# Scattered additions ordered only at a change of expert, and the experts' work in three parts instead of two

## What was changed

- Two counters instead of one tell of landed additions, one for even and one for odd slot tiles. Addition t waits for t-2 always, and for t-1 only where its slot tile has another expert than t-1. A table `turn` (16 or 0), worked out with the positions, is read into a register for it.
- The parts are 24, 24 and 16 tiles. `place` runs the chain of position finding for two parts instead of one; the scatter of part p+1 runs during part p, about 5/4 times as fast as the pairs of slot tiles would need; the pass-through terms are spread over the first two parts.
- A part now touches at most two sequences, not three, so a slot row has 262 numbers, not 264.

```diff
--- before.py
+++ after.py
@@ -54,7 +54,7 @@
 FC = F // P
 
 
-PARTS = [24, 40]
+PARTS = [24, 24, 16]
 FIRST = [sum(PARTS[:p]) for p in range(len(PARTS))]
 NPARTS = len(PARTS)
 NTH = NT // 2
...
@@ -63,13 +63,14 @@
 EARLY = 2 * (NB - PARTS[0] // TPB - 3)
 NFILL = 12
 ZR = [-(-(n + 2) // NFILL) for n in SLOTS]
-NBP = 3
+NBP = 2
 CE = C + 2 + 2 * NBP
 TRASH = [FIRST[1] * P, 0]
+NTRASH = len(TRASH)
 BATCHES = [list(range(FIRST[p] // TT, (FIRST[p] + PARTS[p] - 1) // TT + 1)) for p in range(NPARTS)]
 FLIGHT = 3
-ZGROUPS = NT // TPB
-ZFIRST = PARTS[0] // TPB + 1
+ZTO = [(FIRST[p] + PARTS[p]) // TPB for p in range(1, NPARTS)] + [NT // TPB]
+ZFROM = [PARTS[0] // TPB + 1] + ZTO[:-1]
 part_of = [p for p, n in enumerate(PARTS) for _ in range(n)]
 BIG = 1e30
 
...
@@ -176,6 +177,7 @@
             r["zero"] = c2.enter_context(nc.sbuf_tensor("zerof", [P, 2, NT], F32))
             r["eid"] = c2.enter_context(nc.sbuf_tensor("eid", [P, NPARTS, HT], I32))
             r["eidf"] = c2.enter_context(nc.sbuf_tensor("eidf", [P, NPARTS, HT], F32))
+            r["turn"] = c2.enter_context(nc.sbuf_tensor("turn", [P, NPARTS, HT], I32))
             r["npair"] = c2.enter_context(nc.sbuf_tensor("npair", [P, NPARTS, 1], I32))
             for n, w in {"tri": P, "ones": P, "iota_e": ET, "iota_t": HT, "spare": NT}.items():
                 r[n] = c2.enter_context(nc.sbuf_tensor(n, [P, w], F32))
...
@@ -1121,7 +1123,7 @@
 
         self.p, self.n, self.t0 = p, n, FIRST[p]
         self.at = slice(self.t0, self.t0 + n)
-        self.dif = sb("dif", [P, n])
+        self.dif, self.next = sb("dif", [P, n]), sb("next", [P, SLOTS[p] + 1])
         self.idxf, self.oh, self.ohs = sb("idxf", [P, n, 2]), sb("oh", [P, 2, n, ET]), sb("ohs", [P, n, E])
         self.cum, self.rank = sb("cum", [P, 2, n, E]), sb("rank", [P, n, E])
         self.cnt, self.cnt_i, self.base, self.tend = sb("cnt", [P, E]), sb("cnt_i", [P, E], I32), sb("base", [P, E]), sb("tend", [P, E])
...
@@ -1166,8 +1168,8 @@
     def counts(self, pe, r, bank):
 
         ohs, w = self.ohs[:, :, :].rearrange("p t e -> p (t e)"), self.n * E
-        pe.matmul(bank[0][:, 0:w], r["tri"][:, :], ohs, start=True, stop=True)
-        return pe.matmul(bank[1][:, 0:w], r["ones"][:, :], ohs, start=True, stop=True)
+        pe.matmul(bank[:, 0:w], r["tri"][:, :], ohs, start=True, stop=True)
+        return pe.matmul(bank[:, 256:256 + w], r["ones"][:, :], ohs, start=True, stop=True)
 
     def ranks(self, dve, s, r, bank):
 
...
@@ -1175,8 +1177,8 @@
         cum, rank, cnt, base, tend = self.cum, self.rank, self.cnt, self.base, self.tend
         for c in range(2):
             s.mark(dve.tensor_reduce(r["zero"][:, c, self.at], self.oh[:, c, :, E:ET], AX_X, ALU.add))
-        s.mark(dve.tensor_copy(rank[:, :, :], bank[0][:, 0:w]))
-        s.link(dve.tensor_copy(cum[:, 0, :, :], bank[1][:, 0:w]))
+        s.mark(dve.tensor_copy(rank[:, :, :], bank[:, 0:w]))
+        s.link(dve.tensor_copy(cum[:, 0, :, :], bank[:, 256:256 + w]))
         s.link(dve.tensor_tensor(rank[:, :, :], rank[:, :, :], cum[:, 0, :, :], ALU.subtract))
         src, sh = 0, 1
         while sh < n:
...
@@ -1211,6 +1213,8 @@
         ht = SLOTS[p] + 2
         s.link(dve.tensor_tensor(self.cmp[:, :, :], wide(tend[:, None, :], 1, ht), wide(r["iota_t"][:, 0:ht, None], 2, E), ALU.is_le))
         s.link(dve.tensor_reduce(self.eidf[:, :], self.cmp[:, :, :], AX_X, ALU.add))
+        s.link(dve.tensor_tensor(self.next[:, :], self.eidf[:, 1:ht], self.eidf[:, 0:ht - 1], ALU.not_equal))
+        s.mark(dve.tensor_scalar(r["turn"][:, p, 1:ht], self.next[:, :], 16.0, None, ALU.mult))
         s.link(dve.tensor_scalar(self.eidf[:, :], self.eidf[:, :], float(E - 1), None, ALU.min))
         s.mark(dve.tensor_copy(r["eid"][:, p, 0:ht], self.eidf[:, :]))
         s.link(dve.tensor_copy(r["eidf"][:, p, 0:ht], self.eidf[:, :]))
...
@@ -1265,7 +1269,7 @@
         ext_zero = sem("ez")
         CONSTS = ["tri", "ones", "iota_e", "iota_t", "spare"]
         LAST0 = PARTS[0] // TPB - 1
-        bank = [ps[:, 7, 0:256], ps[:, 7, 256:512]]
+        bank = ps[:, 7, :]
 
         with nc.Block() as block:
             @block.sync
...
@@ -1486,14 +1490,14 @@
         def sem(name):
             return ctx.enter_context(nc.semaphore("l_" + name))
 
-        chain = Chain(ctx, nc, 1, PARTS[1])
+        chains = [Chain(ctx, nc, p, PARTS[p]) for p in range(1, NPARTS)]
         w_in = sb("w_in", [P, 2, 2, FC * C])
         step, w_dif, w_sig, oh_done, cnt_mm, pos_done, tr_done, tr_copy, z_done = (
             sem(n) for n in ("step", "dif", "sig", "oh", "cnt", "pos", "tr", "trc", "z"))
         w_ld = [[sem(f"w{m}{q}") for q in range(2)] for m in range(2)]
         z_st = [sem(f"zst{q}") for q in range(2)]
         ov = out.rearrange("b (n j p) c -> (b n) p j c", p=P, j=TPB)
-        banks = [ps[:, 0, :], ps[:, 1, :]]
+        ZFIRST = ZFROM[0]
 
         with nc.Block() as block:
             @block.sync
...
@@ -1515,8 +1519,9 @@
 
             @block.tensor
             def _(pe):
-                pe.wait_ge(oh_done, 1)
-                chain.counts(pe, r, banks).then_inc(cnt_mm, 1)
+                pe.wait_ge(oh_done, NPARTS - 1)
+                for i, chain in enumerate(chains):
+                    chain.counts(pe, r, ps[:, i, :]).then_inc(cnt_mm, 1)
                 for e in range(E):
                     for half in range(4):
                         m, h, n = half // 2, half % 2, 4 * e + half
...
@@ -1532,8 +1537,9 @@
 
             @block.scalar
             def _(act):
-                act.wait_ge(w_dif, 1)
-                chain.shares(act, r, w_sig)
+                for i, chain in enumerate(chains):
+                    act.wait_ge(w_dif, i + 1)
+                    chain.shares(act, r, w_sig)
                 for e in range(E):
                     for half in range(4):
                         m, h = half // 2, half % 2
...
@@ -1544,19 +1550,22 @@
             @block.vector
             def _(dve):
                 s = Steps(dve, step)
-                chain.difference(dve, r, w_dif)
-                chain.chosen(dve, s, r)
-                dve.nop().then_inc(oh_done, 1)
+                for chain in chains:
+                    chain.difference(dve, r, w_dif)
+                for chain in chains:
+                    chain.chosen(dve, s, r)
+                    dve.nop().then_inc(oh_done, 1)
                 for n in range(2):
                     zero_terms(dve, k, r, zb, n, 0, z_done, z_st)
-                dve.wait_ge(cnt_mm, 1)
-                chain.ranks(dve, s, r, banks)
-                dve.wait_ge(w_sig, 1)
-                chain.extras(dve, s, r)
-                for n in range(2, 4):
-                    zero_terms(dve, k, r, zb, n, 0, z_done, z_st)
-                chain.positions(dve, s, r, pos_done)
-                for n in range(4, ZFIRST):
+                for i, chain in enumerate(chains):
+                    dve.wait_ge(cnt_mm, i + 1)
+                    chain.ranks(dve, s, r, ps[:, i, :])
+                    dve.wait_ge(w_sig, i + 1)
+                    chain.extras(dve, s, r)
+                    for n in range(2 + 2 * i, 4 + 2 * i):
+                        zero_terms(dve, k, r, zb, n, 0, z_done, z_st)
+                    chain.positions(dve, s, r, pos_done)
+                for n in range(2 * NPARTS, ZFIRST):
                     zero_terms(dve, k, r, zb, n, 0, z_done, z_st)
 
             @block.gpsimd
...
@@ -1594,14 +1603,16 @@
         hit, part, share = sb("hit", [P, 2, 2]), sb("part", [P, 2, NBP]), sb("share", [P, 2, NBP])
         idx = sb("idx", [P, SLOTS[half] + 2], I32)
         x_ld = [sem(f"x{j}") for j in range(2)]
-        tx_done, xt_done, w1_done, up_done, silu_done, down_done, y_done, meta_done, add_done, step = (
-            sem(n) for n in ("tx", "xt", "w1", "up", "silu", "down", "y", "meta", "add", "step"))
+        tx_done, xt_done, w1_done, up_done, silu_done, down_done, y_done, meta_done, step = (
+            sem(n) for n in ("tx", "xt", "w1", "up", "silu", "down", "y", "meta", "step"))
+        add_done = [sem(f"add{q}") for q in range(2)]
         px, ph, py = ps[:, 0, :], ps[:, 1:3, :], ps[:, 3:5, :]
         xv = d[f"slot_x{half}"][0:HT * P, :].rearrange("(n p) c -> n p c", p=P)
         rows = out.rearrange("b t c -> (b t) c")
         ov = out.rearrange("b (n j p) c -> (b n) p j c", p=P, j=TPB)
-        later = list(range(FIRST[1], NT)) if half == 0 else []
-        terms = list(range(ZFIRST, ZGROUPS)) if half == 0 else []
+        later = list(range(FIRST[half + 1], FIRST[half + 1] + PARTS[half + 1])) if half + 1 < NPARTS else []
+        terms = list(range(ZFROM[half], ZTO[half])) if later else []
+        due = [min(len(later), (i + 1) * len(later) * 5 // (NPAIR * 4)) for i in range(NPAIR)]
         scat = [sem(f"scat{q}") for q in range(FLIGHT)]
         z_done, z_st = sem("z"), [sem(f"zst{q}") for q in range(2)]
         META = 5 + nb
...
@@ -1725,7 +1736,7 @@
                 def weigh(t, q):
```

(37 more changed lines are left out.)

## What the kernel has to compute

```python
def _L0_ffn_ref(x, gate_w, expert_bias, w1, w2):
    logits = jnp.einsum('btd,ed->bte', x, gate_w) + expert_bias
    topk_logits, topk_idx = jax.lax.top_k(logits, TOP_K)          # TOP_K = 2
    topk_w = jax.nn.softmax(topk_logits, axis=-1)
    onehot = jax.nn.one_hot(topk_idx, E_TOT, dtype=x.dtype)       # E_TOT = 12
    w = jnp.einsum('btk,btke->bte', topk_w, onehot)
    w_ffn = w[..., :E_FFN]                                        # E_FFN = 8
    w_zero = jnp.sum(w[..., E_FFN:], axis=-1)
    h = jax.nn.silu(jnp.einsum('btd,efd->btef', x, w1))
    y = jnp.einsum('btef,edf->bted', h, w2)
    return jnp.einsum('bte,bted->btd', w_ffn, y) + w_zero[..., None] * x
...
h = _layernorm(x, axis=-1) * (1 + cb) + sb
x = x + gb * _L0_ffn_ref(h, ...)
```

## The kernel as it stood

| what | value |
|---|---|
| time, median of 3 runs | 2913.83 us (2911.63 to 2914.03) |
| the profiled execution | 2909.35 us, span 2907.5 us |
| PE busy | 2549.4 us (88%) |
| DVE busy | 1947.1 us (67%) |
| ACT busy | 1660.9 us (57%) |
| POOL busy | 740.5 us (25%) |
| accumulating scatters (L1750) | 118, from 2271.3 to 2899.8 us |

### Its profile

How to read it: one execution, slowest core, us unless ns; L and a number is a source line. 1 busy time by engine, 2 the same in 40 slices (tenths; PEclk the granted TensorE clock), 3 DMA queues, 4 the chain that set the end, 5 groups by cost and what they waited for, 6 DMA issues and landing times. The chain is left out here.

```text
span 2907.5 us, 45704 instructions
## 1 busy us (share of the span) xinstructions
PE 2549.4 (88%) x15964; PEld 1304.6 (45%) x15965; DVE 1947.1 (67%) x3197; ACT 1660.9 (57%) x2970; POOL 740.5 (25%) x688
## 2 busy tenths in 40 slices
PE   6984899999999999999999999996765866489885
PEld 4552233333333333333333333322654756378774
DVE  5885978888888888788787887812564433255553
ACT  2664057777777777777777777784333423144442
POOL 2545101111101101110110110011466466523333
PEclk8997589999999999999999999997875988799998
DMA  5897712364155235415523440004857455333332
GB/s 162 226 260 201 116 44 36 67 121 56 51 92 95 34 70 96 66 40 96 96 32 72 71 56 24 16 13 113 231 168 216 94 103 105 79 57 59 59 59 44
DMA packets 211710, 268.63 MB, mean 92 GB/s; under 512 B 26928, under 2 KB 173136, under 8 KB 209104
## 3 DMA queue, kind: packets, MB, share of 16 engines
q1 hardware_dynamic: 172816, 218.90, 33.9%
q0 software_dynamic: 31584, 41.17, 7.9%
q10 hardware_dynamic: 7136, 6.32, 0.7%
HBM read 135.64 MB, written 129.89 MB: 91 GB/s over the span
## 5 line engine op out<-in xcount | busy, mean ns | idle before, releaser
L1071 DVE TENSOR_REDUCE mxc<-ps 128x2 f32<-128x1024 f32 (+4 forms) x1168 | 1298.1, 1148 | 294.5 <-PE ps L979 182.1
L1052 ACT ACTIVATE probs<-ps 128x512 f32<-128x512 f32 (+1 forms) x2240 | 1184.3, 587 | 401.4 <-PE ps L1009 371.6
L1009 PE MATMUL ps<-qs,ks 99*128 99x512 bf16 (+3 forms) x2560 | 736.2, 350 | 6.5 <-ACT probs L1052 4.5
L979 PE MATMUL ps<-ks,qs 96*128 96x512 bf16 (+3 forms) x2560 | 696.7, 362 | 48.4 <-PEq L260 35.3
L1025 PE MATMUL ps<-probs,vs 128*32 128x512 f32 (+3 forms) x5120 | 600.0, 541 | 1.2 <-issue 0.5
L1009 PEld LDWEIGHTS ps<-qs,ks 99*128 99x128 bf16 x2560 | 216.0, 97 | 606.6 <-ACT probs L1052 461.1
L937 POOL TENSOR_SCALAR_AFFINE_SELECT probs<-probs 128x512 f32<-128x512 f32 x256 | 162.9, 637 | 992.3 <-ACT probs L1052 992.3
L979 PEld LDWEIGHTS ps<-ks,qs 96*128 96x128 bf16 x2560 | 240.6, 99 | 262.0 <-DVE mxc L1071 61.8
L1663 PE MATMUL ps<-w2t,hid_t 128*128 x944 | 243.3, 403 | 78.5 <-DVE ys L1729 51.6
L1750 POOL DMA_INDIRECT out<-ys,idx x118 | 185.6, 1573 | 348.1 <-DVE ys L1729 223.6
L1654 PE MATMUL ps<-x_t,w_at 128*128 128x128 f32 x1920 | 241.7, 280 | 11.1 <-ACT x_t L1685 8.9
(11 more groups left out here) (170 smaller groups left out, 1835.6 us busy)
## 6 DMA issues: line engine op xcount, KB each, us to landing
ks<-k_parts SPq DMA_DIRECT2D x96, 256.0 KB, 13.2
qs<-q_parts SPq DMA_DIRECT2D x96, 256.0 KB, 14.8
v_ones<-vout SPq DMA_DIRECT2D x64, 256.0 KB, 3.5
vs<-v_ones SPq DMA_DIRECT2D x16, 1024.0 KB, 26.2
attn_t<-o_sb SPq DMA_DIRECT2D x64, 256.0 KB, 3.2
xs<-slot_x SPq DMA_DIRECT2D x122, 132.0 KB
slot_x<-zero SPq DMA_DIRECT2D x12, 1056.0 KB, 10.4
q_parts<-parts SPq DMA_DIRECT2D x96, 128.0 KB, 2.5
```

What stands on the lines that cost most here:

```text
L979: ins = pe.matmul(o[:, h, :], qs[r][0:SROWS, h0 + h, i * P:(i + 1) * P], ks[r][0:SROWS, h0 + h, 512 * c:512 * c + w], start=first, stop=no ...
L1009: ins = pe.matmul(o[:, h, :], ks[r][0:SROWS + MROWS, h0 + h, j * P:(j + 1) * P], qs[r][0:SROWS + MROWS, h0 + h, J * QJ + lo:(J + 1) * QJ], ...
L1052: act.activation(probs[:, (NKT * r + m) % NPB, h0:h0 + nh, 0:QJ - lo], st_view(r, s), ACT.Exp, scale=DH ** -0.5).then_inc(exp_done, 1)
L1071: dve.tensor_reduce(mxc[:, h0:h0 + nh, i, c], red_view(u, at), AX_X, ALU.max).then_inc(red_done, 1)
```

## A guess before measuring

Ordered additions were taken to bound the second part, and GpSimd's waits and slot scatters the first. Gains of about 85 us (first part) and 17 (rest), less about 5 for placing, gave -97 us: 2817 us, range 2785 to 2858.

## Measured

New time over old: 0.9601, so faster.

The kernel takes 2797.97 us (median of 4 runs, 2795.7 to 2799.72) against 2913.93 us before: a ratio of 0.9601, 95% interval 0.9585 to 0.9618. It is 116 us faster, inside the predicted range of 2785 to 2858 us. The profiled execution has a span of 2798.0 us where the one before had 2907.5 us; this difference of 109.5 us is what the traces can be asked about.

The account below looks back on a forecast made before the run.

Parts of the forecast that it names:

- The mechanism: Second part: the wait for landed additions sets 4.54 us per addition, while TensorE with free result buffers repeats in 3.73 us.
- The waits of a part that remain: Additions still wait where the expert changes, seven times a part; four result buffers should absorb it.
- The way of ending slower: Two additions in flight share their queue, each landing twice as late: about 2926 us; slower had a chance of 0.04.
- The first part: First 44 slot tiles, 22 pairs at 8.2 us on GpSimd: 180 to 190 us instead of 272, gain about 85.
- The rest: After the first part: 78 slot tiles at 3.8 us plus two starts, 340 us against 357, a gain of 17.
- The counts of 46 and 32 slot tiles: Slot tiles after the first part: about 78, four more than 74 from padding, 296 us at 3.8 us each.
- The two starts: Starts of the two later parts: 20.60 + 1.56 = 22 us each.
- The placing stage: Second chain of position finding on VectorE gives back about 5 us.

## Review

### Why the prediction was right, and what in it was off

**The main cause is the wait for the addition before.** In the kernel before, each accumulating DMA into `out` was issued only after the one before had landed. With that wait alone taken away (it stays at a change of expert), and the parts left at 24 and 40 tiles, the kernel took 2799.1 us, as much as with the whole change (2798.0 us); the ratios to the kernel before are 0.9594 and 0.9601. With the three parts and every addition still ordered it took 2918.3 us, the time of the kernel before (ratio 1.0006, interval 0.9997 to 1.0016). So all of the 116 us come from two additions in flight.

**The mechanism was forecast rightly.** The prediction read from the timeline that additions 4.54 us apart set the pace while TensorE could repeat in 3.73 us. Afterwards the last part runs at TensorE's 3.73 us per tile (3.77 on average), and the down matmuls, idle for 78.5 us before, for want of an emptied bank above all, show no idle time. VectorE's wait for landed additions fell from 234.1 to 13.5 us.

**The waits of a part that remain cost next to nothing,** as the prediction said of the four buffers. It counted seven, one for each change of expert; in the changed kernel's last part ten of the 31 intervals between additions are near the 4.54 us of an ordered pair, two of them the first two, which are always ordered. With two parts and additions in flight, the second took 274.0 us from its first to its last addition, for 73 intervals: 3.75 us each against TensorE's 3.73, under 2 us in all.

**The way of ending slower did not come.** It was that two additions in flight would each land twice as late. An addition takes 3.8 us to land in the median, before and after, and none took longer than 3.9 after.

**The first part was mis-sized.** The prediction gave it 180 to 190 us, a gain of about 85 us, with GpSimd at 8.2 us per pair of slot tiles as the limit; it took 169.6 us, a gain of 102. The two additions and 2.1 slot scatters of its sum come to 6.5 us, and the other 1.7 us stood for register reads and pass-through terms. GpSimd needs 6.37 us for a pair with two slot scatters. Its 93 DMAs in the part, busy for 119.5 us and with 0.30 us before each, come to 6.7 us per pair. The register read adds nothing to that: the second addition starts 1.93 us after the first, with 0.30 us between them as between two slot scatters, which read nothing. TensorE, at 2 x 3.73 = 7.46 us per pair, is therefore the limit, at 163 us busy of 170, and its clock rose from 0.86 to 0.99 of full speed. Of the 102 us, about half is the wait's and half the third part's: either one alone brings the first part from 271.5 to about 217 us (217.7 with the additions in flight, 216.0 with three parts).

**The rest was mis-sized the other way.** Predicted was a gain of 17 us (357 to 340); the trace gives 10.7 (357.1 to 346.4). The counts of 46 and 32 slot tiles were exact, and they took 289 us, not 296. The two starts took 31.4 and 25.7 us, not 22 each. Of the 9.2 us by which the first is longer than the start of the second part before (22.2 us), 6.6 lie before the first load of slots: four slot scatters (5.1 us) are left over behind the last addition. Another 2.6 lie behind the load: the up matmuls of the second tile take 3.75 us, where they took 2.02 in the start of the kernel before, at a granted clock of 0.56 over the stretch against 0.66. This error and that of the first part (17 us more gained there, 6 us less here) partly cancel in the total, which is luck.

**The prediction did not part the two halves, and one of them is worth nothing.** With additions in flight, the third part (24, 24 and 16 tiles, not 24 and 40) saves 48 us in the first. Up to the last addition there GpSimd has 36 fewer slot scatters to issue (44, not 80) at 1.28 us, 46 us, and four fewer pass-through terms at 1.44 us, 6 us; then TensorE is the limit. It costs 50 us later (346.4 against 296.2 us): a second start of 25.7 us, a first start longer by 9.2 us, three more intervals between additions at 3.8 us (four padding tiles more, less the one interval that becomes a start), and about 4 us of slightly longer intervals. With every addition ordered the two are 55 and 58 us. The sizes of the parts alone do not win that gain either: with the same three parts, but two token tiles scattered after each pair instead of about one, the first part took 196.3 us, not 169.6, and the kernel 2832.2 us (ratio 0.9699, not 0.9601).

**The placing stage was right in size, and its cause is open.** The prediction put 5 us on VectorE's second chain of position finding; the first addition indeed starts 4.1 us later, at 2275.4 us. But with two parts and additions in flight, where there is no second chain, it starts at 2275.2 us. From the first DMA of that stage (a load of the experts' weights) to the first addition it is 69.9 us before and 70.8 with two parts and additions in flight. With the second chain it is 71.5 us in the changed kernel, 72.9 with every addition ordered and 74.7 with the slot scatters bunched, so the chain may account for 1 to 5 us. In the changed kernel more than half of the delay is there before the stage begins (that first DMA starts at 2203.8 us, not 2201.5). These are single executions, and no run separates the two.

On why an order between additions is kept at all, the Trainium skill (DMA: Bandwidth & Descriptors, Rules for kernel authors) says that an accumulating DMA reads its destination and writes it later with nothing held in between, so another accumulation's write to the same bytes is lost if it lands in the gap. No run here shows such a loss. It would bear on two slot tiles of different experts, which may hold the same token; tiles of one expert never do.

### What to carry to other kernels

Where an ordered chain of DMAs sets the pace, look for the pairs that can't touch the same bytes and wait only between the others. Two semaphores and a table read into a register did this at no visible cost, and brought 118 us of 2918 in the run with two parts. Once the chain is gone, count the issuing engine's work by iteration: bunched slot scatters made a pair 10.35 us long on GpSimd where TensorE needed 7.46, and spreading the same scatters out gave about 30 us. Price a finer split by both sides, since here it saved 48 us in the first part and paid 50 us in starts, padding and slightly longer intervals.

### What the runs showed that was not expected

- The read of a table entry into a register of GpSimd is hidden while its engine still issues the DMA before: 0.30 us between two additions with it, and 0.30 us between two slot scatters without it. Where GpSimd waits for a result, an addition with the read starts 1.39 us after the result is written and one without it 0.81 us; that the read is the cause was not tested.
- With every addition ordered and three parts, additions landed in up to 5.9 us (4.6 at most in the kernel before), and a tile took 4.85 us in the second part, not 4.54. Long intervals, of 6.3 to 6.6 us, follow additions of pass-through terms. That the two share a queue was not tested.
- The start of a part costs more than its instructions: between two parts TensorE is busy for 12.2 of 31 us and 9.8 of 25 us, at a granted clock of 0.56 and 0.62, where it has 1.00 in the last two parts.
